# A fused feed-forward, attention, feed-forward kernel: who scales the block maxima, and two orders in the second feed-forward part

## The chip, the cores and the metric

The kernel runs on one core of a Trainium2 chip. The metric is device time in microseconds (us) of one execution, as the median of several runs. Lower is better. The engines are named TensorE (PE in the profile, PEld for its weight loads), VectorE (DVE), ScalarE (ACT), GpSimd (POOL) and SyncE (SP).

## What is computed

The input is x of 8 sequences x 512 rows x 128 columns, float32. Three blocks follow each other:

```python
x = x + 0.5 * ffn(layernorm(x), w_gate, w_up, w_down)
x = x + attention(layernorm(x), W_q, W_k, W_v)      # causal, one head of width 128
x = x + 0.5 * ffn(layernorm(x), w_gate, w_up, w_down)
```

The feed-forward part has 352 hidden columns and quantises the inputs of each product, x and h as well as the weights, to a 4-bit grid in blocks of 16:

```python
def fp4_quant_dequant(x):                 # blocks of 16 along the last axis
    scale = jnp.maximum(jnp.max(jnp.abs(xb), axis=-1, keepdims=True) / 6.0, 1e-12)
    idx = jnp.searchsorted(_MID, jnp.abs(xb / scale))
    return _GRID[idx] * jnp.sign(xb) * scale

gate, y = fp4_linear(x, w_gate), fp4_linear(x, w_up)
return fp4_linear(jax.nn.silu(gate) * y, w_down)
```

## The kernel before

All eight sequences stay in SBUF in the tile `resid` (128 partitions x 32 row tiles x 128). The weights are quantised once at the start. Then come the first feed-forward part (`ffn(0)`, on VectorE `first_ffn_step`), the attention (`att_step`) and the second feed-forward part (`ffn(B)`, B = 8). `run_layers` (L298) writes the order of the pieces out by hand, the same for every engine. Each engine's block is a stream of its own in that order, and the streams meet only in semaphores: `wait_ge(s, n)` holds an engine's queue until the counter has reached n, so an instruction that waits holds all that stands behind it on its engine.

**Steps and pairs.** A feed-forward part works on one sequence a step. Step k (0 to 9) is cut into four pieces (`parts` 0 to 3) and holds stages of several sequences at once. A sequence has four row tiles, handled as two pairs: the even pair 2g and the odd pair 2g + 1, where g is k in the first part and k + 8 in the second. Buffers of a pair come twice, with index j = 0 for even and 1 for odd pairs. `start` is true in the first part and false in the second. `seq(k)` is true for steps that begin a sequence, `pair(n)` for pairs that exist, B = 8 and PAIRS = 2.

**What happens to a pair**, in order:
- TensorE: gate (L1333, into the bank `b_g`) and up product (L1343, into `b_u`), 2 x (128 x 352).
- ScalarE: silu of the gate (L744), which empties `b_g`.
- VectorE: hidden product silu x up (`hidden`, L984), block maxima (`h_largest`, L988), then the scaling of the 44 maxima per row by 1/6 with a lower bound (`h_down`) and the reciprocal (`h_inverse`, L1006). Who runs `h_down` is told below.
- ScalarE: the negative scales from the same numbers (`h_scales`, L717).
- GpSimd: quotient hidden x reciprocal (`h_quotient`, L556). ScalarE: its square (`h_square`, L754, into `b_s`). VectorE: two passes that round to the grid (`h_add_magic` L1027, `h_take_magic` L1035). GpSimd: product with the scales (`h_rescale`, L575, one instruction for each half t of the pair).
- TensorE: transposes of the quantised values (`h_transpose`, L1357), again into `b_g`; they wait for the silu that still has to read this bank. ScalarE copies them out half by half (`h_copy`, L768). The next odd gate needs the bank again and waits for both copies.
- TensorE: down product (`down`, L1382), six matmuls for each half t, into the bank `b_d`. In the first part, and for one sequence of the second, a matmul with the identity (L1378) first adds `resid`. In the second part ScalarE copies a finished sequence to `down_out` (L779), and GpSimd adds it to `resid` (L583).

**The rows x** of a sequence go through stages of the same kind: statistics (L953, L959), inverse deviation on GpSimd (L491 to L498), normalising on ScalarE (`x_normalise`, L700), maxima, scaling and reciprocal on VectorE (L964, L971, L977), quotient on GpSimd (L529), square on ScalarE (`x_square_in_bank`, L727), two rounding passes (L1016, L1022), rescale (L542), transposes (L1314) and a copy (`x_copy`, L738) on which the next even gate waits. In the first part each step has all of them. In the second, steps 1, 3 and 5 scale rows and steps 2 and 4 normalise some; the rest was done during the attention.

**Who scales the block maxima.** In the first part `h_down_by_gpsimd(n)` is true for pairs n < 11: GpSimd runs `h_down` (L547) after its rescale of an earlier pair and ahead of its quotient or rescale of the rows. From pair 11 on, and in the whole second part, VectorE does (L992). `h_largest_done` and `wait_h_down` give the counts to wait for in each case.

**The order on ScalarE** in piece 0 of a step (L787): scales of the odd pair before, scales of the rows, silu of the even pair, square of the rows. The scales wait for `s_hq` (GpSimd's rescale of the pair two before, which reads the same buffer) in the second part and for most of the first.

**The order on TensorE** in a step (L1388): even gate; even up; transposes of pair 2g - 3; in the first part the second half (t = 1) of the down product of pair 2g - 4; odd gate; down product of pair 2g - 3; odd up; transposes of pair 2g - 2; transposes of the next rows; down product of pair 2g - 2, in the first part its half t = 0 alone, in the second both.

## Time and profile before

| | |
|---|---|
| median of 3 runs | 266.99 us (266.81 to 267.32) |
| the profiled execution | 266.91 us |
| its span, first to last instruction | 265.1 us |
| mean granted TensorE clock | 0.987 of full speed |
| instructions | 4943 |
| busy: TensorE / VectorE / GpSimd / ScalarE | 89% / 84% / 75% / 67% |
| first part, attention, second part, about | 24 to 110, 110 to 178, 178 to 262 us |

How to read the profile's rows: a timeline row gives start and duration in us, engine, line, operation, output <- inputs with their sizes, and how many equal instructions in a row it merges; in brackets stands how long the engine sat idle before it and who ended that wait. The recorded duration of an instruction overlaps a little with the next one's on VectorE, ScalarE and GpSimd, so distances from start to start say more about an engine's pace than sums of durations. A row of the view by stretch gives the stretch, its length, and for each engine its busy time and number of instructions.

### The profile page before, as it was taken

The numbers are of one execution on the slowest core, as the hardware profiler recorded it, in microseconds if no ns is written. First come the engines' busy times: TensorE is split into PE (matmuls) and PEld (weight loads), VectorE is DVE, ScalarE is ACT, GpSimd is POOL, SyncE is SP. The second block draws the span as 40 slices with busy tenths as digits, with TensorE's granted clock in tenths as the row PEclk, the third lists the DMA queues.
The fourth block names the chain that finished last, engine by engine and source line by source line (L and its number), as shares of the span: only waits on it lengthen the run. The fifth ranks groups of instructions, "written<-read, shape, count | busy, mean of one in ns | idle before, by whom it ended". The sixth has DMA issues, their size and how long they took to land.

```text
span 265.1 us, 4943 instructions
## 1 busy us (share of the span) xinstructions
PE 235.3 (89%) x1419; PEld 182.0 (69%) x1419; DVE 223.7 (84%) x601; ACT 177.0 (67%) x379; POOL 199.7 (75%) x266
## 2 busy tenths in 40 slices
PE   0492879999999899999999999998689999989995
PEld 0461557787787679977788766874458668768685
DVE  3786999999999968528789999959999998987873
ACT  2555577786787465865579888994657767655571
POOL 4667699999999987545456989736788898796681
PEclk9997699999999999999999999999999999999999
DMA  7900000000000000000000000000000010010104
GB/s 174 254 0 1 0 2 2 0 2 1 0 2 1 0 1 2 1 2 0 0 4 1 0 2 1 0 4 0 0 1 22 21 40 29 15 40 11 31 1 119
DMA packets 7424, 5.24 MB, mean 20 GB/s; under 512 B 294, under 2 KB 6630, under 8 KB 7398
## 3 DMA queue, kind: packets, MB, share of 16 engines
q1 hardware_dynamic: 6822, 4.56, 6.3%
q10 hardware_dynamic: 576, 0.38, 0.6%
q8 instruction: 11, 0.18, 0.3%
q14 instruction: 15, 0.12, 0.1%
HBM read 2.83 MB, written 2.10 MB: 19 GB/s over the span
## 4 chain that ended last, share of the span: by engine, by line
PE 34%; DVE 22%; POOL 21%; issue 15%; ACT 5%; DMA 1%; POOLq 0%; DVEq 0%; ACTq 0%
PE b_d L1382 6%; POOL hq L575 5%; PE b_s L1428 5%; POOL h_v L556 4%; PE b_g L1333 3%; DVE hid L984 3%; DVE h_amax L988 3%; PE b_u L1343 3%; PE b_g L1357 3%; PE b_u L1442 2%; PE b_g L1455 2%; PE b_d L1455 2%; DVE h_sum L1027 2%; DVE x_sum L1016 2%; DVE x_ngrid L1022 2%
## 5 line engine op out<-in xcount | busy, mean ns | idle before, releaser
L556 POOL TENSOR_TENSOR h_v<-hid,h_inv 128x704 f32<-128x704 f32 x31 | 43.4, 1401 | 10.0 <-DVE h_inv L1006 9.7
L1382 PE MATMUL b_d<-wdT,hqT 128*128 128x128 f32 x372 | 50.2, 276 | 0.5 <-ACT hqT L768 0.5
L575 POOL TENSOR_TENSOR hq<-h_ngrid,h_nscale 128x352 f32<-128x352 f32 x63 | 48.4, 790 | 2.2 <-DVE h_ngrid L1035 1.9
L1382 PEld LDWEIGHTS b_d<-wdT,hqT 128*128 128x128 f32 x372 | 45.9, 191 | 2.9 <-ACT resid L773 0.7
L1333 PE MATMUL b_g<-wguT,xqT 128*128 128x352 f32 x124 | 43.7, 476 | 3.1 <-ACT sg L744 1.5
L1343 PE MATMUL b_u<-wguT,xqT 128*128 128x352 f32 x128 | 43.6, 463 | 1.2 <-DVE hid L984 1.2
L768 ACT ACTIVATE hqT<-b_g 128x384 f32<-128x384 f32 x64 | 27.9, 487 | 12.3 <-PE b_g L1357 12.1
L984 DVE TENSOR_TENSOR hid<-sg,b_u 128x704 f32<-128x704 f32 x32 | 28.0, 876 | 6.8 <-PE b_u L1343 5.2
L1343 PEld LDWEIGHTS b_u<-wguT,xqT 128*128 128x128 f32 x128 | 22.9, 190 | 14.1 <-DVE hid L984 3.8
L1333 PEld LDWEIGHTS b_g<-wguT,xqT 128*128 128x128 f32 x124 | 21.8, 194 | 13.3 <-ACT hqT L768 2.9
L700 ACT ACTIVATE xn<-resid,both_nmean_rstd,both_rstd 128x128 f32<-128x128 f32 x64 | 26.9, 484 | 6.0 <-POOL both_nmean_rstd L498 5.9
L1357 PEld LDWEIGHTS b_g<-ident,hq 128*128 128x128 f32 x192 | 21.9, 141 | 12.8 <-ACT sg L744 7.5
L744 ACT ACTIVATE sg<-b_g 128x704 f32<-128x704 f32 x31 | 23.3, 750 | 10.6 <-PE b_g L1333 10.4
L1027 DVE SCALAR_TENSOR_TENSOR h_sum<-b_s,h_v 128x704 f32<-128x704 f32 x31 | 26.9, 867 | 4.0 <-ACT b_s L754 3.9
L1357 PE MATMUL b_g<-ident,hq 128*128 128x128 f32 x192 | 27.4, 276 | 2.7 <-ACT sg L744 1.7
L988 DVE TENSOR_REDUCE h_amax<-hid 128x44 f32<-128x704 f32 x32 | 28.1, 879 | 0.4
L1035 DVE SCALAR_TENSOR_TENSOR h_ngrid<-b_s,h_sum 128x704 f32<-128x704 f32 x31 | 27.2, 878 | 0.3
L754 ACT ACTIVATE b_s<-h_v 128x704 f32<-128x704 f32 x31 | 23.7, 763 | 5.6 <-POOL h_v L556 5.1
L1428 PE MATMUL b_s<-anT,aqT 128*128 128x128 f32 (+3 forms) x64 | 21.4, 435 | 0.0
L717 ACT ACTIVATE h_nscale<-h_down_scale 128x44 f32<-128x44 f32 x32 | 7.5, 236 | 20.4 <-POOL hq L575 12.9
L1215 DVE CUSTOM_DVE_ANT_0 masked<-b_s,above 128x128 f32<-128x128 f32 (+3 forms) x32 | 15.3, 477 | 6.8 <-PE b_s L1428 3.3
L859 ACT ACTIVATE probs<-masked,nmax 128x128 f32<-128x128 f32 (+3 forms) x32 | 17.9, 558 | 4.0 <-DVE nmax L1215 3.7
(128 smaller groups left out, 475.7 us busy)
## 6 DMA issues: line engine op xcount, KB each, us to landing
out<-resid SPq DMA_DIRECT2D x7, 256.0 KB, 2.3
resid<-L_attn_x SPq DMA_DIRECT2D x2, 256.0 KB, 4.8
w_gate_raw<-L_ffn_w_gate SPq DMA_DIRECT2D x1, 176.0 KB
w_up_raw<-L_ffn_w_up SPq DMA_DIRECT2D x1, 176.0 KB
w_down_raw<-L_ffn_w_down ACTq DMA_DIRECT2D x1, 176.0 KB, 5.1
out<-resid SPq DMA_DIRECT2D x1, 128.0 KB, 1.8
out<-resid SPq DMA_DIRECT2D x2, 64.0 KB, 1.6
qkv_raw<-L_attn_W_q ACTq DMA_DIRECT2D x1, 64.0 KB, 2.8
```

Of the source, the lines that this page charges most:

```text
L556: g.tensor_tensor(h_v4[:, j, :].rearrange("p (n k) -> p n k", k=BLOCK), hid[:, j, :, :].rearrange("p t (n k) -> p (t n) k", k=BLOCK), h_in ...
L575: g.tensor_tensor(hq[:, j, t, 0:F].rearrange("p (n k) -> p n k", k=BLOCK), h_ngrid[:, j, t * F:(t + 1) * F].rearrange("p (n k) -> p n k", ...
L768: s.activation(hqT[:, n % 2, t, :], b_g[:, t, 0:FC * P], ACT.Copy).then_inc(s_hqT, 1)
L984: v.tensor_tensor(hid[:, j, :, :], sg[:, j, :, :], b_u[:, :, 0:F], ALU.mult).then_inc(s_h, 1)
L988: v.tensor_reduce(h_amax[:, j, :, 0:4], hid[:, j, :, :].rearrange("p t f -> p (t f)").rearrange("p (a c k) -> p a c k", c=4, k=BLOCK), AX. ...
L1027: v.scalar_tensor_tensor(halves(h_sum, j), b_s[:, :, 0:F], ROUND_BASE, halves(h_v4, j), ALU.add, ALU.add).then_inc(s_hsum, 1)
L1035: v.scalar_tensor_tensor(halves(h_ngrid, j), b_s[:, :, 0:F], ROUND_BASE, halves(h_sum, j), ALU.add, ALU.subtract).then_inc(s_hgrid, 1)
L1333: last = t_.matmul(gate_bank(n)[:, t, 0:F], xqT[:, par, c * P:(c + 1) * P], wguT[:, 0, :], start=True, stop=True)
L1343: last = t_.matmul(b_u[:, t, 0:F], xqT[:, par, c * P:(c + 1) * P], wguT[:, 1, :], start=True, stop=True)
L1357: last = t_.transpose(b_g[:, t, c * P:(c + 1) * P], hq[:, j, t, c * P:(c + 1) * P], ident[:, :])
L1382: last = t_.matmul(at, hqT[0:r, j, t, c * P:(c + 1) * P], wdT[0:r, c, :], start=not start and not before_last and c == 0, stop=(c == FC - 1))
L1428: t_.matmul(b_s[:, i % 2, 0:w], aqT[:, par, i * P:(i + 1) * P], anT[:, par, 0:w], start=True, stop=True).then_inc(s_sc, 1)
```

## The change

1. In the first part VectorE runs `h_down` for all pairs, at the places that its code had for the later ones: after the reciprocal of the row maxima for an odd pair, after the second rounding pass of the rows for an even one. GpSimd's `h_down`, its semaphore and the three helper functions go. All waits count `s_hmath` as 2n + 1 (maxima) and 2n + 2 (scaled).
2. In the second part ScalarE runs the silu of the even pair at the head of piece 0, ahead of the odd pair's scales and the rows' scales. The first part keeps its order.
3. In the second part TensorE runs half t = 1 of the even pair's down product one step later, behind the transposes of pair 2g - 3 and ahead of the odd gate, as in the first part. That holds for the pairs whose half falls in steps 2 to 8; the last even pair keeps both halves together.

```diff
--- before.py
+++ after.py
@@ -170,7 +170,6 @@
         s_silu = sem("silu_done")
         s_h = sem("hidden_done")
         s_hmath = sem("h_scale_math")
-        s_hdown = sem("h_down_scale_by_gpsimd")
         s_hinv = sem("h_inv_ready")
         s_hns = sem("h_nscale_ready")
         s_hv = sem("h_v4_ready")
@@ -247,18 +246,6 @@
                     eng.wait_ge(s_both_rstd, 2 * (n - self.first_joint) + 2)
                 else:
                     eng.wait_ge(self.s_rstd, 2 * self.alone(n) + 2)
-
-        def h_down_by_gpsimd(n):
-            return n < 2*B-5
-
-        def h_largest_done(n):
-            return n + 1 if h_down_by_gpsimd(n) else 2 * n + 1 - (2*B-5)
-
-        def wait_h_down(eng, n):
-            if h_down_by_gpsimd(n):
-                eng.wait_ge(s_hdown, n + 1 - 0)
-            else:
-                eng.wait_ge(s_hmath, h_largest_done(n) + 1)
 
         ffn_norm = LayerNorm("ffn_norm", 1, B)
         att_norm = LayerNorm("att_norm", 0, 4)
@@ -544,13 +531,6 @@
                                 x_nscale[:, 0:T * NB].unsqueeze(2).to_broadcast([P, T * NB, BLOCK]),
                                 ALU.mult).then_inc(s_xq, 1)
 
-            def h_down(n, j, start):
-                pool.wait_ge(s_hmath, h_largest_done(n))
-                if not start:
-                    pool.wait_ge(s_hns, n - 1)
-                g.tensor_scalar(h_down_scale[:, j, :].rearrange("p (a c) -> p a c", c=4), h_amax[:, j, :, 0:4],
-                                TIE_DOWN / 6.0, LEAST_SCALE, ALU.mult, ALU.max).then_inc(s_hdown, 1)
-
             def h_quotient(n, j):
                 pool.wait_ge(s_hinv, n + 1)
                 g.tensor_tensor(h_v4[:, j, :].rearrange("p (n k) -> p n k", k=BLOCK),
@@ -594,8 +574,6 @@
                             add_down(b - 4)
                         elif pair(2 * k - 3):
                             h_rescale(2 * g - 3, 1, start and k == 2)
-                        if start and pair(2 * k - 1) and h_down_by_gpsimd(2 * g - 1):
-                            h_down(2 * g - 1, 1, k == 1)
                         if x1 and not scaled_in_attention(base, x1):
                             pool.wait_ge(s_xsum, base + x1[0])
                             x_quotient(base + x1[0], x1[1])
@@ -609,8 +587,6 @@
                         if pair(2 * k - 2):
                             h_rescale(2 * g - 2, 0, start and k == 1)
                     if 2 in parts:
-                        if start and seq(k) and h_down_by_gpsimd(2 * g):
-                            h_down(2 * g, 0, k == 0)
                         if x1:
                             if start:
                                 pool.wait_ge(s_xT, x1[0] - 1)
@@ -710,7 +686,7 @@
                              scale=-1.0 / TIE_DOWN).then_inc(s_xscale, 1)
 
             def h_scales(n, j, start):
-                wait_h_down(act, n)
+                act.wait_ge(s_hmath, 2 * n + 2)
                 if not start:
                     act.wait_ge(s_hq, 2 * n - 2)
 
@@ -785,11 +761,14 @@
 
                     x1, x2 = rows_to_scale(base, b, k, new_rows), rows_to_normalise(base, b, k, new_rows)
                     if 0 in parts:
+                        early_silu = not start
+                        if early_silu and seq(k):
+                            silu(2 * g, 0, start and k == 0)
                         if pair(2 * k - 1):
                             h_scales(2 * g - 1, 1, start and k == 1)
                         if x1:
                             x_scales(base + x1[0])
-                        if seq(k):
+                        if not early_silu and seq(k):
                             silu(2 * g, 0, start and k == 0)
                         if x1:
                             x_square_in_bank(base + x1[0], x1[0] if start else g + 1)
@@ -990,7 +969,7 @@
                                 ALU.max, apply_absolute_value=True).then_inc(s_hmath, 1)
 
             def h_down(n, j, start):
-                dve.wait_ge(s_hmath, h_largest_done(n))
+                dve.wait_ge(s_hmath, 2 * n + 1)
                 if not start:
                     dve.wait_ge(s_hns, n - 1)
 
@@ -1000,7 +979,7 @@
                                 ALU.mult, ALU.max).then_inc(s_hmath, 1)
 
             def h_inverse(n, j, start):
-                wait_h_down(dve, n)
+                dve.wait_ge(s_hmath, 2 * n + 2)
                 if not start:
                     dve.wait_ge(s_hv, n - 1)
                 v.reciprocal(h_inv[:, j, :], h_down_scale[:, j, :]).then_inc(s_hinv, 1)
@@ -1076,7 +1055,7 @@
                         h_largest(2 * g - 1, 1)
                     if x1:
                         x_inverse(x1[0])
-                    if pair(2 * k - 1) and not h_down_by_gpsimd(2 * g - 1):
+                    if pair(2 * k - 1):
                         h_down(2 * g - 1, 1, k == 1)
                     if pair(2 * k - 2):
                         h_add_magic(2 * g - 2, 0)
@@ -1101,7 +1080,7 @@
                         h_largest(2 * g, 0)
                     if x1:
                         x_take_square(x1[0])
-                    if seq(k) and not h_down_by_gpsimd(2 * g):
+                    if seq(k):
                         h_down(2 * g, 0, k == 0)
                     if pair(2 * k - 1):
                         h_take_magic(2 * g - 1, 1, k == 1)
@@ -1397,7 +1376,7 @@
                             up(2 * g, 0, k % 2, start and k == 0)
                         if pair(2 * k - 3):
                             h_transpose(2 * g - 3, 1, False, seq(k), not start and k == B + 1)
-                        if start and pair(2 * k - 4):
+                        if pair(2 * k - 4) and (start or 2<=k<=B):
                             down(2 * g - 4, 0, g - 2, b - 2, k - 2, start, (1,))
                         if seq(k):
                             gate(2 * g + 1, 1, g, k % 2,
@@ -1416,7 +1395,7 @@
                                 pe.wait_ge(s_xgrid, base + LATE_SCALED[k] + 1)
                             x_transpose(g + 1, early_rows((k + 1) % 2) if start else late_rows(b + 1), False)
                         if pair(2 * k - 2):
-                            down(2 * g - 2, 0, g - 1, b - 1, k - 1, start, (0,) if start else (0, 1))
+                            down(2 * g - 2, 0, g - 1, b - 1, k - 1, start, (0,) if (start or 2<=k + 1<=B) else (0, 1))
                 return step
 
             def scores(n, i, par, b, first):
```

## Rows read from the trace of the kernel before

**Rows 1.** The profile's page, part 1: busy us, share of the span, instructions

```profile
PE 235.3 (89%) x1419; PEld 182.0 (69%) x1419; DVE 223.7 (84%) x601; ACT 177.0 (67%) x379; POOL 199.7 (75%) x266
```

**Rows 2.** Busy time by stretch: length, PE, PEld, DVE, ACT, POOL, clock, DMA, GB/s

```profile
59.70:70.19 10.49, 10.35 (x67) 8.25 (x66) 10.31 (x24) 8.04 (x19) 10.02 (x16) 1.00 0.00 1
...
192.96:203.71 10.75, 9.80 (x58) 7.35 (x57) 10.28 (x23) 8.04 (x17) 9.06 (x12) 1.00 0.01 3
203.71:214.00 10.29, 9.81 (x59) 7.35 (x58) 9.71 (x18) 6.58 (x14) 9.08 (x10) 1.00 0.09 25
214.00:224.12 10.12, 9.79 (x59) 7.34 (x57) 8.98 (x21) 7.28 (x16) 9.07 (x13) 1.00 0.09 28
224.12:233.95 9.83, 9.58 (x59) 7.42 (x57) 9.66 (x18) 6.74 (x14) 8.08 (x9) 1.00 0.10 28
233.95:244.41 10.46, 9.79 (x58) 7.34 (x57) 7.96 (x13) 5.91 (x12) 7.89 (x9) 1.00 0.09 27
```

**Rows 3.** Timeline of GpSimd, step 4 of the first part

```profile
61.31 0.36 POOL L551 TENSOR_SCALAR h_down_scale<-h_amax 128x44 f32<-128x44 f32 x1
61.76 1.06 POOL L529 TENSOR_TENSOR x_v<-xn,x_inv 128x512 f32<-128x512 f32 x1
```

**Rows 4.** Timeline of TensorE, steps 4 and 6 of the first part

```profile
61.28 1.35 PE L1343 MATMUL b_u<-wguT,xqT 128*128 128x352 f32 x4
62.77 0.88 PE L1357 MATMUL b_g<-ident,hq 128*128 128x128 f32 x6
...
82.24 1.35 PE L1343 MATMUL b_u<-wguT,xqT 128*128 128x352 f32 x4
83.43 0.82 PE L1357 MATMUL b_g<-ident,hq 128*128 128x128 f32 x6
84.08 0.39 PE L1378 MATMUL b_d<-resid,ident 128*128 128x128 f32 x2
```

**Rows 5.** Timeline of VectorE, steps 3, 5 and 6 of the first part

```profile
47.84 0.89 DVE L984 TENSOR_TENSOR hid<-sg,b_u 128x704 f32<-128x704 f32 x1 [0.17 <-PE b_u L1343]
...
71.22 0.35 DVE L977 RECIPROCAL x_inv<-x_down_scale 128x33 f32<-128x33 f32 x1
...
72.23 0.42 DVE L1006 RECIPROCAL h_inv<-h_down_scale 128x44 f32<-128x44 f32 x1
...
81.70 0.35 DVE L977 RECIPROCAL x_inv<-x_down_scale 128x33 f32<-128x33 f32 x1
...
82.82 0.42 DVE L1006 RECIPROCAL h_inv<-h_down_scale 128x44 f32<-128x44 f32 x1
```

**Rows 6.** The two lines that scale maxima: count, min/median/max ns, first and last start

```profile
L998 DVE TENSOR_SCALAR h_down_scale<-h_amax x21: 141/190/202, 82.0 to 252.8; 128x44 f32<-128x44 f32 x21
...
L551 POOL TENSOR_SCALAR h_down_scale<-h_amax x11: 360/364/366, 23.1 to 77.9; 128x44 f32<-128x44 f32 x11
```

**Rows 7.** Timeline of TensorE, step 2 of the second part

```profile
194.15 1.35 PE L1343 MATMUL b_u<-wguT,xqT 128*128 128x352 f32 x4
196.20 0.87 PE L1357 MATMUL b_g<-ident,hq 128*128 128x128 f32 x6 [0.70 <-ACT sg L744]
197.32 1.45 PE L1333 MATMUL b_g<-wguT,xqT 128*128 128x352 f32 x4 [0.25 <-ACT hqT L768]
```

**Rows 8.** Timeline of ScalarE, steps 1 to 3 of the second part

```profile
191.82 0.60 ACT L738 ACTIVATE xqT<-b_x 128x512 f32<-128x512 f32 x1 [0.31 <-PE b_x L1314]
...
195.26 0.24 ACT L717 ACTIVATE h_nscale<-h_down_scale 128x44 f32<-128x44 f32 x1 [0.79 <-POOL hq L575]
195.40 0.74 ACT L744 ACTIVATE sg<-b_g 128x704 f32<-128x704 f32 x1
...
202.43 0.60 ACT L738 ACTIVATE xqT<-b_x 128x512 f32<-128x512 f32 x1
...
206.38 0.60 ACT L727 ACTIVATE b_x<-x_v 128x512 f32<-128x512 f32 x1
207.06 0.87 ACT L768 ACTIVATE hqT<-b_g 128x384 f32<-128x384 f32 x2
```

## The prediction

> **What bounds the kernel now.** I read the page's busy shares first [rows 1]: TensorE 89%, VectorE 84%, GpSimd 75%. No engine is full over the whole span, so the bound has to be found stretch by stretch. The change touches the two feed-forward parts (about 24 to 110 us and 178 to 262 us); the attention between them only moves with them.
>
> First part. The steps repeat every 10.49 us (first line of [rows 2]). In one of them TensorE is busy 10.35, VectorE 10.31 and GpSimd 10.02 us. The reader should see that all three are nearly full. GpSimd is in fact the fullest: its instructions follow each other with gaps of 0.05 to 0.1 us and no wait is shown ahead of any of them [rows 3]. TensorE loses 0.30 us a step: from the even up product to the transposes it takes 1.49 us in step 4, but 1.19 in step 6, where VectorE already scales the maxima [rows 4]. VectorE waits 0.17 us a step for the odd up product [rows 5].
>
> Second part. Between the even gate of step 2 and that of step 7 lie 51.45 us in five steps [rows 2]. TensorE sets them, with two holes a step. Hole one: the transposes wait 0.70 us for the even silu in step 2 [rows 7]; that silu stands behind the scales on ScalarE, and those wait 0.79 us for GpSimd's rescale [rows 8]. Hole two: from transposes to odd gate 1.12 us pass [rows 7], where the same transposes alone take 0.65 [rows 4], and the gate itself takes 1.45 rather than 1.35, together 0.5 us. It waits for ScalarE's copy out of the bank. Step 5 shows only hole two, so TensorE's own work is 9.83 - 0.5 = 9.33 us a step. Over that the five steps have 1.42, 0.96, 0.79, 0.50 and 1.13 us, in all 4.80: 2.5 of hole two, 2.3 of hole one.
>
> **Part one of the change: eleven scalings move from GpSimd to VectorE, first part only.** GpSimd gives back 61.76 - 61.31 = 0.45 us twice a step [rows 3], so its step falls to about 9.6 us. TensorE falls to 10.49 - 0.30 = 10.19, since silu no longer stands behind a scaling that GpSimd does late. VectorE pays. From the reciprocal of the row maxima to that of the block maxima it took 1.01 us without the scaling and 1.12 with it [rows 5]: 0.11 each, since a scaling of 0.14 to 0.20 us [rows 6] overlaps its neighbours. Two a step are 0.22. Its step without the wait is 10.49 - 0.17 = 10.32; the restart behind that wait is up to 0.06 more, so 10.26 to 10.32, and with the scalings 10.48 to 10.54 against 10.49 now. VectorE takes over from GpSimd at the same pitch. Over steps 2 to 5 that is -0.04 to +0.2; step 1, in which VectorE is already full, adds up to 0.2. In step 0 the even scaling comes about 0.8 us earlier, but nothing follows from it: the next square there stands behind ScalarE's normalising. I take **0.0**, bounds -0.3 and +0.5. The upper bound for a scaling whose neighbours depend on it is its whole 0.20 us [rows 6]: 11 x 0.20 = 2.2 if VectorE's wait also stayed.
>
> A rule speaks against this part. The trace first: the 21 scalings that VectorE does now take 0.202 us at most [rows 6], though GpSimd is busy 75% of the time [rows 1], so none was held up while it ran. The Trainium skill, "SBUF — State Buffer", section "Who interferes with whom", says that VectorE in a two-port mode and GpSimd exclude each other for a whole instruction, and that tensor_scalar can enter such a mode. By it a scaling would wait out part of GpSimd's instruction; the trace does not agree for this shape.
>
> **Part two: even silu ahead of the scales, second part.** Silu then starts with the end of its gate (192.96 + 1.35 = 194.31) and not at 195.40 [rows 2, 7, 8], if ScalarE is free. The scales come after it; GpSimd needs them a step later, so their delay of at most 0.7 us costs nothing. If that cover went, it would be 0.24 us a step [rows 8].
>
> **Part three: the second half of the even down product goes from the end of a step to behind the transposes of the next, second part.** No matmul is added or lost; half a down product is 0.7 us (half of 12 matmuls, in 1.34 to 1.41 us). It fills hole two: transposes plus half are 0.65 + 0.70 = 1.35 us, the copy lets the gate go after 1.12. Where the copy was the bound the gate comes 0.23 us later than now, in exchange for 0.7 less at the end of the step before. There the next gate becomes bound by the copy of its rows: now it starts 0.54 us behind that copy's end in step 2 (192.42) and 0.68 in step 3 (203.03) [rows 2, 8]; it can follow it by 0.06.
>
> **The sum for the second part** is not 4.8, because what lies behind TensorE is nearly full too. I walk through the even gates, with durations as they are:
> - Step 2: bound by the copy that ends at 192.42, gate at 192.5 (-0.5).
> - Step 3: silu no longer holds the transposes; TensorE would reach the gate about 202.2, but ScalarE's queue (normalising, scales, down copy, two bank copies, row copy) ends its row copy at 202.8. Gate at 202.8 (-0.9).
> - Step 4: in step 3 the bank copy of 207.06 is queued behind the square of the rows, which starts at 206.38 [rows 8] when GpSimd's quotient is done, and GpSimd hangs on VectorE. The copy comes at best at 206.9, so the odd gate gains 0.16. The next even gate gains the moved half besides: 213.2 (-0.8).
> - Step 5: no such square in step 4; silu's hole and half of hole two go. VectorE's busy time of 8.98 leaves room [rows 2]. 222.7 (-1.4).
> - Step 6: as step 4, with the square of step 5 some 0.4 earlier: 232.6 (-1.4).
> - Step 7: no row work in step 6, VectorE 7.96 busy [rows 2], both holes go: 242.0 against 244.41 (**-2.4**).
>
> VectorE's busy time in the two steps with row work is 9.71 and 9.66 us [rows 2]: those steps can't go down to 9.33. In step 7 and the tail TensorE, VectorE and GpSimd run in a chain of hidden product, quotient and square with the same distances as now; the moved half delays one copy by 0.2 and speeds the next, and I count 0.
>
> Sum: 266.91 us is the profiled execution (span 265.1), 0.08 under the median of 266.99. 266.91 - 0.0 - 2.4 = 264.5; from the median, **264.6**.
>
> **The rivals.**
> - *All holes close.* 4.8 us go, less six late row copies of 0.15: -3.9, and 0.2 from the first part: 262.9. For it: TensorE is the fullest engine. Against: VectorE's 9.71 and the squares in steps 3 and 5.
> - *VectorE pays more than it had in hand.* 0.1 us a scaling that is not hidden is +1.1 in the first part, and its rows bind the second part more: -2.2. 265.9. For it: 10.31 us busy of 10.49 [rows 2].
> - *Slower: the moved half on the way to VectorE.* If the copies out of the bank come no earlier (GpSimd's rescale rather than silu holds the transposes), the odd gate and so the odd up product come 0.3 us later in six steps (2 to 7), and VectorE waits for that product: +1.7, 268.7. It decides if the transposes start less than 0.23 us earlier. Against: GpSimd's rescale of step 2 ends by 195.26, where the scales that wait for it start, and the transposes start at 196.20 [rows 7, 8].
> - *Slower: a scaling on VectorE waits out GpSimd's instruction.* Half a GpSimd quotient (1.06 us, [rows 3]) for eleven scalings, +5.8, with the second part's -2.4: 270.4. Against: the 0.202 us. This is the rule of the Trainium skill named above.
> - *Nothing to measure*, the two parts cancelling.
>
> **How the numbers follow.** The forecast has 0.62 (its own range 264.0 to 265.4), all holes 0.12, VectorE 0.14, the moved half 0.06, the exclusion 0.02, nothing 0.04. A measurement of this kernel tells about 0.2% (0.5 us) from no change. Faster 0.62 + 0.12 + 0.14 = 0.88, same 0.04, slower 0.08. The range goes from 263.0 to 266.2: it leaves out the two slower cases, nothing, and about half of all holes, 0.18.
>
> **What would show it.** First part: step still 10.4 to 10.6 us, GpSimd with waits for VectorE in front of its quotients, VectorE without its 0.17 wait, TensorE's 1.49 at 1.19. Second part: no wait of the transposes for silu; odd gate without its wait for the copy in steps 2, 4, 6 and with one in 3 and 5; distance from the even gate of step 2 to that of step 7 at 49.5 us instead of 51.45; scales behind silu, none waited for. The prediction is wrong if the first part changes by over 0.5 us, or if steps 3 and 5 shrink as much as 2, 4 and 6.

## The result, and the profile after

| | before | after |
|---|---|---|
| median of 4 runs each | 266.9 us (266.81 to 267.32) | **264.7 us** (264.39 to 265.6) |
| ratio, 95% interval | | 0.991 (0.9883 to 0.9938) |
| the profiled execution, its span | 266.91, 265.1 us | 265.6, 263.8 us |

The kernel is faster by 2.2 us, against 2.4 forecast. Part 1 of the page of the kernel after, beside [rows 1]:

```profile
PE 236.7 (90%) x1419; PEld 184.5 (70%) x1419; DVE 223.3 (85%) x612; ACT 177.6 (67%) x379; POOL 195.7 (74%) x255
```

Eleven instructions went from GpSimd to VectorE, as the change says. VectorE's busy time did not grow by them, which is no proof that they cost nothing: overlapped starts and the longer record of an instruction that waited change that sum too. Distances have to tell. Most of this case is read from one table, the starts of the even gates on TensorE. It is worked out from the timelines of TensorE, and the experiments below stand in it too. "Part 1, 2 to 6" is the distance from the even gate of step 2 to that of step 6 in the first part; "to part 2" goes on from there to the even gate of step 1 in the second part; then come steps 1 to 2 and 2 to 7 of the second part, and from there to the end of the span, which is known to 0.1 us only.

```
                     profiled  first | part 1  to     | part 2  part 2 | to
                        us     gate  | 2 to 6  part 2 | 1 to 2  2 to 7 | the end
before                266.91   16.47 | 42.12   100.71 | 11.25   51.45  | 20.69
after                 265.60   17.48 | 41.66   100.85 | 10.77   49.52  | 20.64
e1_scale_only         267.88   17.33 | 41.67   100.84 | 11.26   51.41  | 20.71
e2_silu_only          267.16   17.40 | 42.11   100.70 | 11.26   50.33  | 20.71
e3_half_only          267.20   16.77 | 42.13   100.68 | 11.45   50.82  | 20.67
e4_silu_half          265.73   17.30 | 42.13   100.70 | 10.77   49.53  | 20.59
e5_whole_change       265.08   16.94 | 41.66   100.86 | 10.77   49.53  | 20.65
e6_scale_twice        265.91   16.67 | 42.45   101.19 | 10.76   49.53  | 20.62
e7_odd_by_vector      264.00   16.71 | 41.27   100.76 | 10.77   49.51  | 20.61
e8_copy_first         265.27   17.51 | 41.65   100.84 | 10.76   49.20  | 20.66
e9_both               264.73   17.48 | 41.26   100.73 | 10.76   49.20  | 20.69
e10_odd_again         264.97   17.31 | 41.28   100.78 | 10.76   49.53  | 20.65
e11_whole_again       265.00   16.82 | 41.68   100.86 | 10.77   49.52  | 20.67
e12_even_by_vector    265.75   16.88 | 42.11   100.82 | 10.76   49.53  | 20.67
```

The reader should see two things. Where an edit is the same, a distance repeats within some 0.05 us. The first gate does not: it wanders over 1.04 us whatever the kernel, so the time of one execution says less than its steps. Nor does the stretch ahead of the table's first distance. From the first gate to the even gate of step 2 pass 22.41 us in the kernel before, 22.57 in e7, 23.23 in e12 and 22.88 to 22.90 in all the others. The first two are the executions in which a granted clock of 0.50 ended earliest: the clock is 0.71 from 30 to 31 us in the kernel before and 0.87 from 31 to 32 in e7, while no other run has over 0.60 from 31 to 32. Between the two profiled executions the five distances give 0.46 - 0.14 + 0.48 + 1.93 + 0.05 = 2.78 us, and the times differ by 1.31. The rest is the start: the even gate of step 2 came 1.48 us later in the kernel after (40.36 against 38.88), 1.01 of it by the first gate and 0.47 by the two steps behind it.

**Second part.** Busy time by stretch in the kernel after, from even gate to even gate (columns as in [rows 2]):

```profile
193.64:203.93 10.29, 9.85 (x56) 7.37 (x57) 10.08 (x24) 7.61 (x17) 8.59 (x12) 1.00 0.01 2
203.93:214.34 10.41, 9.71 (x58) 7.55 (x56) 9.74 (x16) 6.75 (x15) 9.32 (x10) 1.00 0.09 26
214.34:223.79 9.45, 9.45 (x58) 7.47 (x57) 8.82 (x23) 7.39 (x17) 8.64 (x12) 1.00 0.09 28
223.79:233.71 9.92, 9.71 (x59) 7.54 (x57) 9.68 (x17) 6.74 (x15) 8.69 (x10) 1.00 0.10 29
233.71:243.16 9.45, 9.45 (x59) 7.47 (x57) 7.97 (x13) 6.03 (x13) 7.87 (x9) 1.00 0.09 28
```

Steps 4 and 6 are TensorE from end to end, 9.45 of 9.45 us. Step 2 keeps its 10.29 us: the even gate of step 3 (203.93) follows ScalarE's copy of its rows, which ends at 203.88. Steps 3 and 5 keep a hole, and the timeline of TensorE after says which (the transposes of step 2, then step 3, then the odd gate of step 5):

```profile
196.36 0.87 PE L1336 MATMUL b_g<-ident,hq 128*128 128x128 f32 x6
...
203.93 1.45 PE L1312 MATMUL b_g<-wguT,xqT 128*128 128x352 f32 x4
205.22 1.35 PE L1322 MATMUL b_u<-wguT,xqT 128*128 128x352 f32 x4
206.40 0.82 PE L1336 MATMUL b_g<-ident,hq 128*128 128x128 f32 x6
207.06 0.83 PE L1361 MATMUL b_d<-wdT,hqT 128*128 128x128 f32 x6
208.59 1.45 PE L1312 MATMUL b_g<-wguT,xqT 128*128 128x352 f32 x4 [0.70 <-ACT hqT L744]
...
227.96 1.45 PE L1312 MATMUL b_g<-wguT,xqT 128*128 128x352 f32 x4 [0.21 <-ACT hqT L744]
```

The transposes (206.40) follow the up product at once; before the change those of step 2 waited 0.70 us for silu [rows 7] and those of this step started 1.58 us behind theirs (206.48 and 204.90). The half down product (207.06) stands where the first hole two was, and what is left of that hole is the 0.70 us ahead of the odd gate. ScalarE shows why:

```profile
205.42 0.76 ACT L720 ACTIVATE sg<-b_g 128x704 f32<-128x704 f32 x1 [0.86 <-PE b_g L1312]
206.57 0.24 ACT L693 ACTIVATE h_nscale<-h_down_scale 128x44 f32<-128x44 f32 x1 [0.40 <-POOL hq L555]
206.72 0.22 ACT L685 ACTIVATE x_nscale<-x_down_scale 128x33 f32<-128x33 f32 x1
207.53 0.60 ACT L703 ACTIVATE b_x<-x_v 128x512 f32<-128x512 f32 x1 [0.59 <-POOL x_v L516]
208.07 0.85 ACT L744 ACTIVATE hqT<-b_g 128x384 f32<-128x384 f32 x2
```

In step 3 silu now starts with its gate, ahead of the scales. In step 2 it does not: ScalarE first runs the square of an earlier pair (194.87) and starts silu at 195.57, so the transposes start 1.43 us behind the up product (194.93) and not 1.19. The copy out of the bank (208.07) is queued behind the square of the rows (207.53), and that waits for GpSimd's quotient.

**First part.** VectorE in step 4 of the kernel after (timeline), to be read beside [rows 5]:

```profile
61.24 0.88 DVE L967 TENSOR_REDUCE h_amax<-hid 128x44 f32<-128x704 f32 x1
62.03 0.36 DVE L956 RECIPROCAL x_inv<-x_down_scale 128x33 f32<-128x33 f32 x1
62.30 0.14 DVE L977 TENSOR_SCALAR h_down_scale<-h_amax 128x44 f32<-128x44 f32 x1
62.36 0.88 DVE L1006 SCALAR_TENSOR_TENSOR h_sum<-b_s,h_v 128x704 f32<-128x704 f32 x1
63.15 0.42 DVE L985 RECIPROCAL h_inv<-h_down_scale 128x44 f32<-128x44 f32 x1
...
69.75 0.42 DVE L985 RECIPROCAL h_inv<-h_down_scale 128x44 f32<-128x44 f32 x1
70.08 0.83 DVE L963 TENSOR_TENSOR hid<-sg,b_u 128x704 f32<-128x704 f32 x1
```

From 62.03 to 63.15 are 1.12 us, as forecast for a step with the scaling. The hidden product (70.08) starts 0.33 us behind the reciprocal, with no wait. GpSimd waits now, where it had no wait before (in this step and at the start of the next):

```profile
65.45 0.20 POOL L478 TENSOR_TENSOR both_var_eps<-both_mean_var,eps 128x4 f32<-128x4 f32 x1 [0.36 <-DVE both_mean_var L938]
...
69.06 1.06 POOL L529 TENSOR_TENSOR xq<-x_ngrid,x_nscale 128x512 f32<-128x512 f32 x1 [0.47 <-issue]
```

On ScalarE silu still stands behind the scales, and these now wait for GpSimd's rescale, where they waited 1.12 us for its scaling before:

```profile
62.81 0.24 ACT L693 ACTIVATE h_nscale<-h_down_scale 128x44 f32<-128x44 f32 x1 [0.79 <-POOL hq L555]
...
63.08 0.74 ACT L720 ACTIVATE sg<-b_g 128x704 f32<-128x704 f32 x1
```

### The profile page after: what moved, and what is told of

It reads as the page before. It is cut to its first block, busy times and chain, and to the rows that moved or that the text cites. A ratio compares the mean times of both kernels' runs of the same rounds, so it can differ in the third digit from the quotient of the medians.

```text
span 263.8 us, 4943 instructions
## 1 busy us (share of the span) xinstructions
PE 236.7 (90%) x1419; PEld 184.5 (70%) x1419; DVE 223.3 (85%) x612; ACT 177.6 (67%) x379; POOL 195.7 (74%) x255
## 4 chain that ended last, share of the span: by engine, by line
PE 42%; DVE 23%; issue 14%; POOL 13%; ACT 4%; DMA 1%; DVEq 0%; POOLq 0%; ACTq 0%
PE b_d L1361 8%; PE b_g L1312 6%; PE b_s L1407 5%; DVE hid L963 4%; PE b_u L1322 4%; DVE h_amax L967 3%; PE b_g L1336 3%; POOL hq L555 3%; POOL h_v L536 3%; PE b_u L1421 2%; PE b_g L1434 2%; PE b_d L1434 2%; DVE h_ngrid L1014 2%; DVE x_amax L943 2%; PE b_g L1269 2%
## 5 line engine op out<-in xcount | busy, mean ns | idle before, releaser
L1361 PE MATMUL b_d<-wdT,hqT 128*128 128x128 f32 x372 | 51.1, 276 | 0.7 <-ACT hqT L744 0.7
L1312 PE MATMUL b_g<-wguT,xqT 128*128 128x352 f32 x124 | 44.5, 482 | 1.8 <-ACT hqT L744 0.9
L744 ACT ACTIVATE hqT<-b_g 128x384 f32<-128x384 f32 x64 | 27.9, 487 | 10.3 <-PE b_g L1336 9.8
L1336 PEld LDWEIGHTS b_g<-ident,hq 128*128 128x128 f32 x192 | 22.1, 141 | 10.2 <-ACT sg L720 5.0
L1336 PE MATMUL b_g<-ident,hq 128*128 128x128 f32 x192 | 27.3, 276 | 0.8 <-POOL hq L555 0.2
L516 POOL TENSOR_TENSOR x_v<-xn,x_inv 128x512 f32<-128x512 f32 x16 | 16.9, 1058 | 4.9 <-DVE x_inv L956 4.7
```

What stands on the lines that cost most here:

```text
L744: s.activation(hqT[:, n % 2, t, :], b_g[:, t, 0:FC * P], ACT.Copy).then_inc(s_hqT, 1)
L1312: last = t_.matmul(gate_bank(n)[:, t, 0:F], xqT[:, par, c * P:(c + 1) * P], wguT[:, 0, :], start=True, stop=True)
L1336: last = t_.transpose(b_g[:, t, c * P:(c + 1) * P], hq[:, j, t, c * P:(c + 1) * P], ident[:, :])
L1361: last = t_.matmul(at, hqT[0:r, j, t, c * P:(c + 1) * P], wdT[0:r, c, :], start=not start and not before_last and c == 0, stop=(c == FC - 1))
```

## The experiments

Ratios are against the kernel before on the same chip, from 5 to 12 runs of each kernel and 11 to 24 of the kernel before. The expectations of e1 and of those that follow were written when the trace of the kernel after was known. Runs e1 to e4 shared one chip, e5 to e8 another, e9 to e11 a third, and e12 had a fourth.

### The three edits apart

**e1_scale_only** is point 1 of the change alone. From the kernel after:

```diff
-                        early_silu = not start
+                        early_silu = False
-                        if pair(2 * k - 4) and (start or 2<=k<=B):
+                        if start and pair(2 * k - 4):
-                            down(2 * g - 2, 0, g - 1, b - 1, k - 1, start, (0,) if (start or 2<=k + 1<=B) else (0, 1))
+                            down(2 * g - 2, 0, g - 1, b - 1, k - 1, start, (0,) if start else (0, 1))
```

> The change's first point alone: VectorE scales all maxima; the second part is as before. Forecast's theory (VectorE takes over from GpSimd at nearly the same pace): the first part's step goes from 10.48 us to 10.40 (as in the changed kernel), so 0.3 us less over steps 2 to 5, and the second part has the same distances as before (51.45 us from the even gate of step 2 to that of step 7). Total -0.3 against before, within 0 to -0.6. Rival (VectorE pays more than it had in hand): +1.1.

Measured: 267.37 us against 267.68, ratio 0.9989 (0.9975 to 1.0003). The interval holds no change; the steps say more: 0.45 us less over four steps, 0.13 given back behind them, second part untouched. By its steps point 1 is worth 0.3 us.

**e2_silu_only** is point 2 alone, in the kernel before:

```diff
+                        early_silu = not start
+                        if early_silu and seq(k):
+                            silu(2 * g, 0, start and k == 0)
                         if pair(2 * k - 1):
                             h_scales(2 * g - 1, 1, start and k == 1)
...
-                        if seq(k):
+                        if not early_silu and seq(k):
                             silu(2 * g, 0, start and k == 0)
```

> The change's second point alone: even silu ahead of the scales in the second part. Walking through the even gates as for the forecast, hole two (0.5 us a step) stays and hole one goes as far as GpSimd's rescale and the square of the rows let it: about -1.0 us in all, nearly all of it in steps 4 and 6. Rival (the holes are independent and all of hole one goes): -2.3.

Measured: 266.15 us, 0.9943 (0.9923 to 0.9963). By steps 1 to 7 of the second part -1.11 us.

**e3_half_only** is point 3 alone, in the kernel before: the two conditions on TensorE of the diff under e1, in the form of the kernel after.

> The change's third point alone: the half down product is moved in the second part, silu stays behind the scales. Theory of the walk: the transposes still start when silu lets them, the odd gate comes 0.23 us later than before, and the 0.7 us saved at the step's end is spent in a longer wait for silu: -0.4 us in all at best, 0 at worst. Rival (hole two goes by itself): -2.5. Rival on the other side (the moved half delays VectorE's hidden product): up to +1.7.

Measured: 267.42 us, 0.9995 (0.998 to 1.0011), which can't be told from no change; by steps -0.43 us. The distance of 11.45 in the table is an accident of that execution (e4, with the same half moved, has 10.77): the granted clock read 0.50 from 190 to 192 us, and the up product at 189.00 took 2.60 us in place of 1.35. It leaves the sum as it is, because the next transposes wait for silu in any case. They start 14.49 us behind the even gate of step 1 (182.46), as in the kernel before (196.20 and 181.71):

```profile
196.95 0.87 PE L1357 MATMUL b_g<-ident,hq 128*128 128x128 f32 x6 [0.41 <-ACT sg L744]
```

**e4_silu_half** is points 2 and 3, without point 1.

> Points two and three together, without point one. Theory: the two need each other, -2.4 us, more than the sum of the two alone (-1.0 and -0.4); the even gates of steps 2 to 7 lie 49.5 us apart instead of 51.45, and the first part's step is 10.48 us. Rival (the parts add): -1.4.

Measured: 265.29 us, 0.9903 (0.9882 to 0.9925). By steps 10.77 + 49.53 = 60.30 against 62.70, -2.40 us, where the two edits alone give -1.11 and -0.43. The view of the waits in the second part shows what the surplus of 0.86 is (what waited <- for whom: us in total, times, longest). Before, 192.9 to 243 us:

```profile
ACT h_nscale L717 <- POOL hq L575: 7.3, 5, 2.0
...
PEld b_g L1357 <- ACT sg L744: 3.9, 5, 1.3
...
PEld b_g L1333 <- ACT hqT L768: 2.5, 5, 0.5
```

With the early silu alone, 193 to 244 us (the gates are L1336 here, the transposes L1360), the wait for silu falls and that for the copy grows:

```profile
PEld b_g L1336 <- ACT hqT L768: 3.0, 5, 1.1
...
PEld b_g L1360 <- ACT sg L744: 1.2, 5, 0.3
```

With the moved half alone the wait for the copy is gone and that for silu grows:

```profile
ACT h_nscale L717 <- POOL hq L575: 6.9, 5, 2.0
PEld b_g L1357 <- ACT sg L744: 5.3, 5, 1.6
```

And with all of the change, 194 to 244 us, both are small:

```profile
PEld b_g L1336 <- ACT sg L720: 1.5, 5, 0.6
PEld b_g L1312 <- ACT hqT L744: 1.3, 2, 0.9
```

The holes stood behind each other in the same step. Whoever closes one lets the other open further, and only both together bring the 2.4 us. The medians say the same with more scatter: against 267.68 the two edits alone give -1.5 and -0.3, together -2.4.

### The size of VectorE's part

**e5_whole_change** is the kernel after once more, as the base on this chip.

> The changed kernel itself again, with more rounds and on the same chip as the next three, as their baseline. Expected: 2.5 us under the kernel before (0.3 by the scalings and 2.2 to 2.4 by the two orders). If the scalings were worth nothing: 2.2; if they cost: under 2.

Measured: 265.08 us against 267.53, 0.9906 (0.9884 to 0.9927).

**e6_scale_twice** doubles the suspected cost: in the kernel after, VectorE runs each of the 16 scalings of the first part a second time, ahead of the real one and into a buffer that nobody reads.

```diff
+                if n < PAIRS * B:
+                    v.tensor_scalar(h_down_again[:, j, :].rearrange("p (a c) -> p a c", c=4), h_amax[:, j, :, 0:4],
+                                    TIE_DOWN / 6.0, LEAST_SCALE, ALU.mult, ALU.max)
```

> The changed kernel, with the scaling of the maxima done twice for each of the 16 pairs of the first part (once more into a buffer that nobody reads). Theory that VectorE alone sets the first part's steps now: its step grows by two scalings of 0.10 to 0.11 us, from 10.40 to 10.61 us, and with steps 1 and 6 the total is 1.1 to 1.3 us over the changed kernel. Rival (TensorE or a loop through GpSimd sets the step): under 0.4 us.

Measured: 266.11 us, 0.9938 (0.9914 to 0.9961), 1.03 us over e5. By steps +0.79 over four steps, or 0.10 a scaling, and +0.33 behind them. Step 1 does not grow (10.34 us in both). So from step 2 on VectorE sets the pace of the first part in the kernel after, and a scaling costs it a tenth of a microsecond though its record is longer (line view, count and min/median/max ns):

```profile
L979 DVE TENSOR_SCALAR h_down_again<-h_amax x16: 140/186/201, 22.6 to 105.4; 128x44 f32<-128x44 f32 x16
```

### What held the first part before

**e7_odd_by_vector** lets VectorE scale the odd pairs alone, and GpSimd the even ones; points 2 and 3 as in the kernel after. **e12_even_by_vector** is its mirror: one scaling a step on each engine as in e7, with the pairs exchanged.

```diff
         def h_down_by_gpsimd(n):
-            return n < 2*B-5
+            return n < 2*B-5 and n % 2 == 0      # e12: n % 2 == 1
         def h_largest_done(n):
-            return n + 1 if h_down_by_gpsimd(n) else 2 * n + 1 - (2*B-5)
+            return n + 1 + sum(not h_down_by_gpsimd(m) for m in range(n))
-                eng.wait_ge(s_hdown, n + 1 - 0)
+                eng.wait_ge(s_hdown, n // 2 + 1)     # e12: (n + 1) // 2
```

> As the changed kernel, but in the first part GpSimd keeps the scaling of the six even pairs and VectorE has that of the odd ones. Theory that VectorE sets the step at 10.40 us and GpSimd has 0.9 us in hand: VectorE's step falls by 0.10 to 10.30, GpSimd's rises by 0.45 to about 10.0, TensorE's own is 10.2; total 0.3 to 0.5 us under the changed kernel. Rival (GpSimd's scaling stands behind its rescale and holds silu, as before): no gain or up to 0.3 us more.

> The mirror image of e7: in the first part GpSimd keeps the scaling of the five odd pairs (1 to 9), VectorE has the even ones and all from pair 10 on. VectorE and GpSimd have the same amount of work as in e7. Theory that the place counts: GpSimd's scaling of an odd pair stands directly ahead of the scales behind which silu waits in the first part, so TensorE's transposes wait for silu again and come about 0.4 us later after VectorE's odd hidden product than in the changed kernel; the step from even gate to even gate is 10.4 to 10.5 us, over four steps 41.6 to 42.0, with a wait on ScalarE for GpSimd's scaling. Rival (only the amount of work on each engine counts): 10.3 us as in e7, 41.3 over four.

Measured: e7 264.0 us, 0.987 (0.9846 to 0.9894), steps of 10.3 us (41.27 over four). e12 265.3 us against 267.6, 0.9915 (0.9897 to 0.9932), steps of 10.5 (42.11), the same as before the change and a little over the 42.0 expected. Its step 1 also took 10.70 us where the others at that clock have 10.34; that was not traced. ScalarE in step 4 of e7:

```profile
61.44 0.24 ACT L717 ACTIVATE h_nscale<-h_down_scale 128x44 f32<-128x44 f32 x1 [0.79 <-POOL hq L575]
...
61.70 0.74 ACT L744 ACTIVATE sg<-b_g 128x704 f32<-128x704 f32 x1
```

and of e12, where the even gate started 1.29 us later (61.24, not 59.95) but silu 1.52 later, so that TensorE's transposes (64.01) wait 0.18 us for it:

```profile
62.96 0.24 ACT L717 ACTIVATE h_nscale<-h_down_scale 128x44 f32<-128x44 f32 x1 [1.15 <-POOL h_down_scale L551]
...
63.22 0.74 ACT L744 ACTIVATE sg<-b_g 128x704 f32<-128x704 f32 x1
```

GpSimd's timeline in e12 shows that it was not full all the same:

```profile
58.41 1.06 POOL L542 TENSOR_TENSOR xq<-x_ngrid,x_nscale 128x512 f32<-128x512 f32 x1 [0.41 <-issue]
59.59 1.39 POOL L556 TENSOR_TENSOR h_v<-hid,h_inv 128x704 f32<-128x704 f32 x1
60.94 1.53 POOL L575 TENSOR_TENSOR hq<-h_ngrid,h_nscale 128x352 f32<-128x352 f32 x2
62.56 0.36 POOL L551 TENSOR_SCALAR h_down_scale<-h_amax 128x44 f32<-128x44 f32 x1
```

So it was the place of one scaling and not GpSimd's load that held the step: rescale, scaling of the odd pair, scales on ScalarE, silu behind them, transposes on TensorE, and with them the odd gate and up product for which VectorE waits (in e12 its hidden product starts 0.43 us behind the reciprocal at 59.10, and 0.47 behind that at 69.57, not 0.33). The odd scaling belongs on VectorE; the even one costs VectorE 0.1 us a step for nothing, since GpSimd has room. The change moves both.

### What holds steps 3 and 5

**e8_copy_first** is the kernel after with ScalarE's square of the rows behind the copy out of the bank, in the second part:

```diff
-                        if x1:
+                        if x1 and start:
                             x_square_in_bank(base + x1[0], x1[0] if start else g + 1)
...
                             h_copy(2 * g - 3, False)
+                        if x1 and not start:
+                            x_square_in_bank(base + x1[0], g + 1)
```

> The changed kernel, but in the second part ScalarE does the copy of the odd pair's transposes ahead of the square of the rows (steps 1, 3 and 5). Theory of the walk: in steps 3 and 5 that square holds the copy and with it the odd gate, by 0.70 and 0.21 us of wait; with the order turned both waits go, the square comes 0.2 us later, and the total is 0.4 to 0.9 us under the changed kernel. Rival (VectorE's 9.7 us of work bind these two steps anyway): within 0.2 us of the changed kernel.

Measured: 265.16 us, 0.9897 (0.9872 to 0.9921), no different from e5. The wait went as expected, but only 0.33 us of the 0.70 + 0.21 came out of the steps. From even gate to even gate, steps 3 and 5 fell from 10.41 and 9.92 us to 9.44 and 9.45, and steps 4 and 6 rose from 9.45 and 9.45 to 10.01 and 10.00. TensorE in e8, odd gate of step 3 and even transposes of step 4:

```profile
207.73 1.35 PE L1314 MATMUL b_g<-wguT,xqT 128*128 128x352 f32 x4
...
216.03 1.20 PE L1338 MATMUL b_g<-ident,hq 128*128 128x128 f32 x6
217.07 0.83 PE L1363 MATMUL b_d<-wdT,hqT 128*128 128x128 f32 x6
```

and VectorE, whose first rounding pass of the rows now waits for the square:

```profile
208.34 0.69 DVE L997 SCALAR_TENSOR_TENSOR x_sum<-b_x,x_v 128x512 f32<-128x512 f32 x1 [0.43 <-ACT b_x L703]
```

The transposes in step 4 take 1.20 us where 0.82 is their time when all input is there. The hole is filled, and a step later VectorE and what follows it are late instead.

**e9_both** is e7 and e8 together, **e10_odd_again** e7 on another chip, **e11_whole_again** the kernel after beside them.

> The two edits that gained put together: GpSimd keeps the scaling of the six even pairs of the first part, VectorE has the others, and ScalarE copies the odd pair's transposes ahead of the square of the rows in the second part. Theory (they lie in different parts and add): the first part's four steps from the even gate of step 2 to that of step 6 take 41.3 us, the second part's five from step 2 to 7 take 49.2; 0.3 us under e7 and 0.7 to 1.0 under the changed kernel. Rival (the shorter first part changes nothing behind it, and the square's 0.3 us is lost in the tail): the same as e7.

> The kernel of e7 again, on the same chip as e9, to tell the gain of the split scaling (0.4 us by the steps) from the luck of the start-up, which differed by up to 0.5 us between the profiles of e5 and e7. If the steps give all of it: about 3.0 us under the kernel before.

> The changed kernel on the same chip as e9 and e10: 2.5 us under the kernel before, 0.4 to 0.5 over e10 and 0.7 to 0.9 over e9 if the steps of the traces tell all.

Measured: e9 264.63 us, 0.9876 (0.9856 to 0.9896); e10 264.84, 0.9878 (0.9857 to 0.9899); e11 264.58, 0.9881 (0.986 to 0.9903), against 267.79. So e11 is 3.2 us under the kernel before, where 2.5 was expected. By the steps e9 is 0.86 us and e10 0.50 us shorter than e11 (the five distances of the table summed). By the times no order among the three can be told. That kernels with e7's and e8's edits are shorter than the one after is shown in their steps; in the medians, whose intervals overlap throughout, it is not. e7's looked a microsecond better than e5's on one chip and, as e10, 0.26 worse than e11's on the next.

## Why the prediction was right, and where it was off

**The second part was right, step by step.** In the kernel after the even gates of steps 2 to 7 start at 193.64, 203.93, 214.34, 223.79, 233.71 and 243.16 us; less 1.16 us, by which the even gate of step 1 lies later than before (193.64 - 10.77 = 182.87 against 192.96 - 11.25 = 181.71), that is 192.5, 202.8, 213.2, 222.6, 232.6 and 242.0, each within 0.1 of the walk. The distance is 49.52 (forecast 49.5). It came out because the walk asked at each step which queue is late next, and did not take the 4.80 us of holes as the gain. The square in steps 3 and 5, named as what stays, is what stays; in step 3 the copy behind it starts at 208.07 - 1.16 = 206.91, where the walk said 206.9. The tail, counted at 0, gave 0.05.

Three of its smaller statements did not hold, and the walk came out in spite of them. TensorE's own work was put at 9.33 us a step; steps 4 and 6 are full at 9.45. The transposes were to wait for silu nowhere, and in step 2 they still do. And VectorE's busy time of 9.7 us was called a floor for steps 3 and 5. It is not one for a single step: in e8 both run at 9.4 to 9.5 us, and the steps behind them pay (10.01 and 10.00).

**What the prediction did not say is how the two edits hang together.** It priced them in one walk, and that was sound, but a reader could take them for separate terms. Alone they bring 1.1 and 0.4 us (e2, e3).

**Part one was mis-sized.** It was put at 0.0; the steps show -0.46 over four, +0.14 behind them, so -0.32, just past the bound of -0.3. Step 1, for which up to 0.2 was allowed because VectorE was held to be full in it, has the same length with the scalings (e1: 40.21 - 29.87 = 10.34 us) as without (e2: 10.35) and with twice as many (e6: 10.34); in e6 VectorE still waits 0.27 us in it. The 9.93 us of that step in the kernel before go with the earlier clock told of above. The term that failed is "the restart behind that wait is up to 0.06 more". VectorE's step, worked out anew: before, 10.48. From reciprocal to hidden product 0.33 in place of 0.57 (0.17 of wait, as its row shows, and 0.07 of restart): -0.24. The hidden product that has waited is recorded at 0.89 us, the other at 0.83, and the next instruction starts 0.75 in place of 0.81 behind it: -0.06. Two scalings, 0.11 and 0.10: +0.21. That is 10.39, and 10.40 was measured. The wait cost 0.30 in all where its row shows 0.17. The 0.14 behind step 6 are VectorE's lag: the hidden product of that step's even pair starts 4.78 us behind its gate in e1 (86.66 - 81.88) and 4.66 in e2 (87.06 - 82.40). The scaling itself was sized right (0.11 forecast, 0.10 by e6).

**"GpSimd is in fact the fullest" led nowhere.** Nothing in the sum hung on it, but it invites the wrong cure. e12 takes 0.45 us a step off GpSimd and gains nothing; e7 takes the same off it and gains 0.2. TensorE's 1.49 us from up product to transposes became 1.41, not the 1.19 that was to be seen, so the step of 10.19 us that the prediction gave TensorE was not reached either. Here the prediction had the wait wrong: it took GpSimd's scaling for all that held silu. Without it the scales ahead of silu wait for GpSimd's rescale (0.79 us in place of 1.12), and silu ends at 63.82, just ahead of the transposes at 63.87. In e7, whose steps are the shortest, it is 1.30 (61.19 to 62.49). This cost nothing in the kernel after, since VectorE sets the pace there.

**The rivals.** That all holes close (-3.9) falls by steps 3 and 5. That VectorE pays 0.1 more a scaling falls by e1. The moved half on the way to VectorE falls by e3, which has just that condition, silu late, and is not slower. Its mechanism is there but small. Counted from the even gate of step 1, the odd gate of step 2 comes 0.26 us later than before and VectorE's hidden product 0.16 later, but the even gate of step 3 comes 0.47 earlier. The exclusion falls too: the 32 scalings in the kernel after took 141 to 201 ns, with GpSimd busy 74% of the time, and in the experiments none took over 202 ns. The Trainium skill, "SBUF — State Buffer", section "Who interferes with whom", lets tensor_scalar be held for the whole of GpSimd's instruction when it runs in a two-port mode; no scaling in any of these runs was held, so for this shape the traces do not agree with it, or this shape does not enter the mode; no run here tells which.

**The time.** 264.6 forecast, 264.7 measured. Part of that is luck: the steps say 2.8 us less, the medians 2.2 here, 2.45 in e5 and 3.2 in e11 for the same two kernels, and the start of an execution moves by more than the difference.

## What to carry to other kernels

Two waits on one resource in the same step (here the bank of the gate, held by silu and then by a copy) must be priced and closed together, since each alone opens the other. An engine that is nearly full is not yet the bound: exchange which of two equal pieces of work it does (e7 against e12) and see whether the place or the load counts. When single executions scatter by more than an edit is worth, compare distances between the same instructions in each trace, which repeat here within some 0.05 us.

## What was not expected of the hardware

**The start of an execution moves by a microsecond.** TensorE's first matmuls, the same in both kernels and ahead of anything that was changed (before, then after):

```profile
10.32 4.01 PE L1290 MATMUL b_g<-ident 128*128 128x128 f32 x20 [3.93 <-DVE x_inv L977]
```

```profile
10.45 4.63 PE L1269 MATMUL b_g<-ident 128*128 128x128 f32 x20 [4.40 <-DVE x_inv L956]
```

The granted clock reads 1.00 in both from 9 to 15 us, so it is not what sets these two apart. Later it differs: the stretch in which it reads 0.50 lies earlier in the kernel before (from 24 to 30 us, then 0.71 from 30 to 31 and 1.00 from there) than in the kernel after (from 27 to 33, then 0.75 from 33 to 34 and 1.00 from there). Before, then after (columns as in [rows 2]):

```profile
31.00:32.00 1.00, 1.00 (x5) 0.57 (x3) 1.00 (x4) 0.77 (x2) 1.00 (x1) 1.00 0.00 0
```

```profile
31.00:32.00 1.00, 1.00 (x3) 0.50 (x3) 1.00 (x4) 0.32 (x3) 0.94 (x2) 0.50 0.00 0
```

Step 1 took 9.93 us in the one and 10.34 in the other. What decides where that stretch lies was not tried.

**A dip of the clock can be free.** In e3 an up product took 1.25 us more than its 1.35 at a granted clock of 0.50. The even gate behind it came 0.68 us later than in e4 (11.45 against 10.77), but the transposes of step 2, which wait for silu, came as late after the even gate of step 1 as in the kernel before, 14.49 us. Nothing of the dip was left there.

**A wait costs more than its row.** On VectorE a hidden product that waited 0.17 us cost the step 0.30: 0.07 from the wait's end to its start, and 0.06 in its own length.
